# Moving two passes over the feed-forward weights into two later stages of a layer kernel

## The edit

Both weight passes lose their stage. The weights are cut into 320 pieces of 128x512, 20 for each of the 16 chunks.

- The abs pass goes into the projection stage: the sync queue issues a chunk's 20 loads behind that chunk's transposed loads, into four buffers, and VectorE sums them after the previous chunk's scan. The thresholds are formed after the last scan.
- The sign pass goes into the second normalisation: VectorE makes the signs of 20 pieces after a chunk's rows; TensorE transposes and ScalarE copies them there. ScalarE's queue issues the loads of the next chunk's pieces between its copies, into 22 buffers.
- To make room in PSUM, `ps_hT` shrinks from two tiles of 2048 to two of 1024, and each 128 rows of the second normalisation run as two halves.
- The transposed loads of W no longer wait for the writes of the sign pass; those loads wait for the cast alone.

```diff
+        PW = 512 if C % 512 == 0 else C
...
+        def wave(k):
+            return range(k * PPC, min((k + 1) * PPC, NPIECE))
...
 # projection stage, sync queue
                                 transpose=True).then_inc(d_xnT4[k % 3], 16)
+                        for ip in wave(k):
+                            _w(sync, v_abs, ip - 3)
+                            w = pieces[ip][3]
+                            rinc(sync.dma_start(out=wslab[:, ip % 4, 0:w],
+                                                in_=piece_src(ip)), d_wf, ip)
...
 # projection stage, VectorE
+                    def abs_seg(vector, k):
+                        for ip in wave(k):
+                            rwait(vector, d_wf, ip)
+                            kind, a, b, w = pieces[ip]
+                            dst = (acc_fc[:, ip:ip + 1] if kind == "fc"
+                                   else acc_pj[:, ip - NFCP:ip - NFCP + 1])
+                            vector.tensor_reduce(
+                                out=dst, in_=wslab[:, ip % 4, 0:w], axis=AX.X,
+                                op=ALU.add, apply_absolute_value=True).then_inc(v_abs, 1)
+
                     vcnt = stats_seg(vector, 0, vcnt)
+                    abs_seg(vector, 0)
                     for k in range(1, NCH):
                         vcnt = stats_seg(vector, k, vcnt)
                         scan_seg(vector, k - 1)
+                        abs_seg(vector, k)
                     scan_seg(vector, NCH - 1)
...
 # second normalisation, buffers
-                ps_hT = [sp7.enter_context(nc.psum_tensor(f"ps_hT{i}", [128, 2048], F32))
+                wslab2 = sb7("wslab2", [128, 22, max(PW, PWP)], F32)
+                nbs2 = sb7("nbs2", [128, 2, max(PW, PWP)], BF16)
+                ssl2 = sb7("ssl2", [128, 2, max(PW, PWP)], BF16)
+                ps_hT = [sp7.enter_context(nc.psum_tensor(f"ps_hT{i}", [128, 1024], F32))
                          for i in range(2)]
...
 # second normalisation, ScalarE (after the loads of x and the two square roots of chunk k)
+                        for idx, ip in enumerate(wk):
+                            if idx < len(wk1):
+                                s2_load(wk1[idx], k + 1)
+                            s2_evac(ip)
...
 # second normalisation, TensorE
-                            _w(tensor, v_out7, gt - 1)
-                            for ct in range(NG):
+                            for hf in range(2):
+                                _w(tensor, v_out7, 2 * gt + hf - 1)
+                                for ctl in range(NG // 2):
...
+                        for ip in wave(k):
+                            kind, a, b, w = pieces[ip]
+                            tensor.wait_ge(v_sg, 2 * ip + 2)
+                            for ctl in range(w // 128):
+                                t = cumt[ip] + ctl
+                                _w(tensor, s_ev2, t - 1)
                                 tensor.transpose(
+                                    ps_bf[t % 2][0:128, 0:128],
+                                    ssl2[:, ip % 2, ctl * 128:(ctl + 1) * 128],
+                                    idbf[:, :]).then_inc(p_tr2, 1)
...
 # second normalisation, VectorE
+                    for k in range(NCH):
+                        ln2_seg(vector, k)
+                        sign_seg(vector, k)
```

More of the change, by code:

```diff
@@ L143, in build_program, with piece_src @@
         g_xp8 = sem("g_xp8"); v_o8 = sem("v_o8"); d_out8 = ring("d_out8", 2)
+        PW = 512 if C % 512 == 0 else C
+        PWP = 512 if H % 512 == 0 else H
+        FCP = C // PW
+        PJP = H // PWP
+        NFCP = NH * FCP
+        NPJP = NC * PJP
+        NPIECE = NFCP + NPJP
+        TPPF = PW // 128
+        TPPP = PWP // 128
+        pieces = []
+        for i in range(NH):
+            for j in range(FCP):
+                pieces.append(("fc", i, j, PW))
+        for jj in range(NC):
+            for sub in range(PJP):
+                pieces.append(("pj", jj, sub, PWP))
+        cumt = [0]
+        for kind, a, b, w in pieces:
+            cumt.append(cumt[-1] + w // 128)
+        NTILE2 = cumt[-1]
+        PPC = -(-NPIECE // NCH)
+        def piece_src(ip):
+            kind, a, b, w = pieces[ip]
+            if kind == "fc":
+                return wfc_d[a * 128:(a + 1) * 128, b * PW:(b + 1) * PW]
+            return wpj_d[a * 128:(a + 1) * 128, b * PWP:(b + 1) * PWP]
+        def wave(k):
+            return range(k * PPC, min((k + 1) * PPC, NPIECE))
+        NW = -(-NPIECE // PPC)
+        FZ_TOTAL = 17
         with nc.Block() as block:
@@ L405, in build_program @@
                 nmrs1 = sb1("nmrs1", [128, TT1], F32)
+                wslab = sb1("wslab", [128, 4, max(PW, PWP)], F32)
+                acc_fc = sb1("acc_fc", [128, NFCP], F32)
+                acc_pj = sb1("acc_pj", [128, NPJP], F32)
                 ps_par = [sp1.enter_context(nc.psum_tensor(f"ps_par{i}", [128, 512], F32))
                           for i in range(4)]
+                ps_misc = sp1.enter_context(nc.psum_tensor("ps_misc", [128, 512], F32))
                 GP1 = 2 * NG
@@ L489, in _, with vst @@
                         scan_seg(vector, k - 1)
+                        abs_seg(vector, k)
                     scan_seg(vector, NCH - 1)
+                    fzc = [0]
+                    def vst(vec, f):
+                        _w(vec, fz, fzc[0])
+                        f().then_inc(fz, 1)
+                        fzc[0] += 1
+                    vector.wait_ge(v_abs, NPIECE)
+                    vst(vector, lambda: vector.tensor_reduce(
+                        out=red1[:, 0:1], in_=acc_fc[:, 0:NFCP], axis=AX.X, op=ALU.add))
@@ new lines, in _ @@
+                    fzc[0] += 1
+                    vst(vector, lambda: vector.tensor_reduce(
+                        out=tot1[0:1, 0:1], in_=ps_misc[0:1, 0:128], axis=AX.X, op=ALU.add))
+                    vst(vector, lambda: vector.tensor_scalar(
+                        out=tot2[0:1, 0:1], in0=tot1[0:1, 0:1],
+                        scalar1=1.0 / (H * C), scalar2=EPS, op0=ALU.mult, op1=ALU.max))
+                    fzc[0] += 1
+                    vst(vector, lambda: vector.tensor_copy(
+                        out=am_fc[:, 0:1], in_=ps_misc[0:128, 256:257]))
@@ new lines, in _ @@
+                    vst(vector, lambda: vector.tensor_scalar(
+                        out=thr_fc[:, 0:1], in0=am_fc[:, 0:1], scalar1=0.7,
+                        scalar2=None, op0=ALU.mult))
+                    vst(vector, lambda: vector.tensor_scalar(
+                        out=nthr_fc[:, 0:1], in0=thr_fc[:, 0:1], scalar1=-1.0,
+                        scalar2=None, op0=ALU.mult))
+                    vst(vector, lambda: vector.tensor_reduce(
+                        out=red1[:, 0:1], in_=acc_pj[:, 0:NPJP], axis=AX.X, op=ALU.add))
@@ new lines, in _ @@
+                    fzc[0] += 1
+                    vst(vector, lambda: vector.tensor_reduce(
+                        out=tot1[0:1, 1:2], in_=ps_misc[0:1, 0:128], axis=AX.X, op=ALU.add))
+                    vst(vector, lambda: vector.tensor_scalar(
+                        out=tot2[0:1, 1:2], in0=tot1[0:1, 1:2],
+                        scalar1=1.0 / (H * C), scalar2=EPS, op0=ALU.mult, op1=ALU.max))
+                    fzc[0] += 1
+                    vst(vector, lambda: vector.tensor_copy(
+                        out=am_pj[:, 0:1], in_=ps_misc[0:128, 256:257]))
@@ new lines, in _ @@
+                    vst(vector, lambda: vector.tensor_scalar(
+                        out=thr_pj[:, 0:1], in0=am_pj[:, 0:1], scalar1=0.7,
+                        scalar2=None, op0=ALU.mult))
+                    vst(vector, lambda: vector.tensor_scalar(
+                        out=nthr_pj[:, 0:1], in0=thr_pj[:, 0:1], scalar1=-1.0,
+                        scalar2=None, op0=ALU.mult))
+                    vst(vector, lambda: vector.tensor_scalar(
+                        out=amsq_pj[:, 0:1], in0=am_pj[:, 0:1], scalar1=am_pj[:, 0:1],
+                        scalar2=None, op0=ALU.mult))
@@ L492, in _ @@
+                    assert fzc[0] == FZ_TOTAL, fzc[0]
                 @block.scalar
@@ L555, in _ @@
                                 ins.then_inc(p_mm4, 1)
+                    tensor.wait_ge(d_prep, 48)
+                    tensor.wait_ge(v_prep, 1)
+                    tensor.wait_ge(fz, 1)
+                    tensor.transpose(ps_misc[0:1, 0:128], red1[:, 0:1],
+                                     id32[:, :]).then_inc(fz, 1)
+                    tensor.wait_ge(fz, 4)
+                    tensor.matmul(ps_misc[0:128, 256:257], ones_row[0:1, 0:128],
+                                  tot2[0:1, 0:1], start=True, stop=True).then_inc(fz, 1)
+                    tensor.wait_ge(fz, 9)
+                    tensor.transpose(ps_misc[0:1, 0:128], red1[:, 0:1],
+                                     id32[:, :]).then_inc(fz, 1)
+                    tensor.wait_ge(fz, 12)
```

(174 more changed lines are left out.)

222 lines of the change are left out of this document (7 added, 215 removed).

## What the kernel has to compute

```python
def ternarize_weight(w):
    abs_mean = jnp.maximum(jnp.mean(jnp.abs(w)), 1e-05)
    thr = 0.7 * abs_mean
    q = jnp.where(w > thr, 1, jnp.where(w < -thr, -1, 0))
    return q * abs_mean            # value of the straight-through form

def attn(x, W, b):                 # W is (4096, 2048)
    gates, values = jnp.split(jnp.einsum('btc,dc->btd', x, W) + b, 2, axis=-1)
    # hidden[t] = sigmoid(gates[t]) * hidden[t-1] + tanh(values[t])
    return associative_scan(scan_op, (sigmoid(gates), tanh(values)), axis=1)

def ffn(x, w_fc, w_proj):          # (5120, 2048) and (2048, 5120)
    h = jnp.square(jax.nn.relu(jnp.einsum('bsd,hd->bsh', x, ternarize_weight(w_fc))))
    return jnp.einsum('bsh,dh->bsd', h, ternarize_weight(w_proj))

x = x + layernorm(attn(layernorm(x), W, b))
x = x + layernorm(ffn(layernorm(x), w_fc, w_proj))
```

## The kernel as it stood

| what | value |
|---|---|
| time, median of 2 runs | 5949.79 us (5940.06 to 5959.53) |
| time of the profiled execution | 5397.34 us |
| its span, slowest core | 5395.8 us (all cores 5353.7 to 5395.8) |
| mean granted TensorE clock of that core | 0.911 of full speed |
| busy: TensorE matmul, VectorE, ScalarE | 69%, 25%, 23% |
| chain that ended last: TensorE, DMA, VectorE, ScalarE | 62%, 12%, 10%, 5% |

### One profiled run, no edit

The page is one execution under the profiler, slowest core; times in us unless marked ns, Lnnn a source line. Parts: engine busy times, 40 slices in busy tenths (PEclk is TensorE's granted clock), DMA queues, the critical chain, the costliest instruction groups (busy, mean ns, idle before and its releaser), DMA issues.

```text
span 5395.8 us, 57419 instructions; the slowest of 8 cores (5353.7 to 5395.8 us)
## 1 busy us (share of the span) xinstructions
PE 3723.3 (69%) x20742; PEld 2157.8 (40%) x20742; DVE 1334.6 (25%) x1862; ACT 1259.7 (23%) x2769; POOL 101.7 (2%) x140
## 2 busy tenths in 40 slices
PE   0003656158888889532696995977959969699697
PEld 0001222047777778432243442433424434344343
DVE  0456555023332232466103003011030020200202
ACT  0003656123333333100321302203113022030120
POOL 0000011000000000000000000000000000000000
PEclk9999999999999999656798997988979989899898
DMA  9887775822222222597755746557466475574653
GB/s 118 223 292 260 257 269 236 167 89 94 94 94 95 87 94 79 204 324 273 186 154 185 165 151 186 150 166 178 151 193 155 145 196 154 175 170 151 162 152 133
DMA packets 951872, 918.24 MB, mean 170 GB/s; under 512 B 878768, under 2 KB 878896, under 8 KB 887088
## 3 DMA queue, kind: packets, MB, share of 16 engines
q1 hardware_dynamic: 916656, 654.52, 42.1%
q0 software_dynamic: 21632, 192.95, 11.6%
q10 hardware_dynamic: 13312, 67.11, 3.8%
HBM read 704.76 MB, written 192.94 MB: 166 GB/s over the span
## 4 chain that ended last, share of the span: by engine, by line
PE 62%; DMA 12%; DVE 10%; ACT 5%; issue 5%; SPq 3%; another core or an unknown queue 2%; ACTq 0%; DVEq 0%; POOLq 0%
PE ps_pj L899 21%; PE ps_fc L887 20%; PE ps_par L550 15%; DMA x_sb<-x 3%; DMA sfc_sb<-sfcT_t 3%; DMA wslab<-wfc 3%; PE ps_bf L345 2%; PE ps_yT L910 2%; DVE st6c L46 2%; DMA wslab<-wpj 2%; PE ps_bf L353 2%; ACT stage_pj L374 2%; DVE st6a L46 1%; DVE out_sb L777 1%
## 5 line engine op out<-in xcount | busy, mean ns | idle before, releaser
L887 PE MATMUL ps_fc<-xn1T_sb,sfc_sb 128*128 128x512 bf16 x5120 | 1135.6, 386 | 298.1 <-DMA sfc_sb<-sfcT_t 283.0
L550 PE MATMUL ps_par<-xnT_sb,wt_sb 128*128 128x256 bf16 x8192 | 934.7, 279 | 296.0 <-ACT g_sb L520 148.2
L899 PE MATMUL ps_pj<-hfc_sb,spj_sb 128*128 128x512 bf16 x5120 | 1108.0, 379 | 15.5 <-ACT hfc_sb L818 15.5
L550 PEld LDWEIGHTS ps_par<-xnT_sb,wt_sb 128*128 128x128 bf16 x8192 | 819.4, 100 | 411.2 <-issue 299.9
L887 PEld LDWEIGHTS ps_fc<-xn1T_sb,sfc_sb 128*128 128x128 bf16 x5120 | 506.6, 99 | 925.3 <-issue 341.3
L899 PEld LDWEIGHTS ps_pj<-hfc_sb,spj_sb 128*128 128x128 bf16 x5120 | 500.8, 98 | 622.8 <-issue 22.0
L46 DVE BATCH_NORM_STATS2 st6c<-ps_yT 128x6 f32<-128x512 f32 x128 | 79.7, 686 | 2369.5 <-PE ps_yT L910 2369.5
L814 ACT ACTIVATE r_sb<-ps_fc,am_fc 128x512 f32<-128x512 f32 x320 | 219.8, 687 | 687.1 <-PE ps_fc L887 683.1
L476 DVE TENSOR_TENSOR_SCAN h_sb<-g_sb,carry,v_sb 128x256 f32<-128x256 f32 x224 | 168.3, 751 | 611.1 <-ACT v_sb L526 593.0
L826 ACT COPY y_sb<-ps_pj 128x512 f32<-128x512 f32 x128 | 74.9, 585 | 1041.3 <-PE ps_pj L899 1041.3
L224 PE MATMUL ps_misc<-id_sb,red 128*1 128x128 f32 x1 | 0.4, 373 | 459.5 <-DVE red L217 459.5
(11 more groups left out here) (76 smaller groups left out, 1619.4 us busy)
## 6 DMA issues: line engine op xcount, KB each, us to landing
sfc_sb<-sfcT_t SPq DMA_DIRECT2D x320, 512.0 KB, 4.6
spj_sb<-spjT_t SPq DMA_DIRECT2D x128, 1280.0 KB, 6.4
wslab<-wfc SPq DMA_DIRECT2D x80, 1024.0 KB, 5.7
wslab<-wpj SPq DMA_DIRECT2D x32, 2560.0 KB, 10.4
x_sb<-x SPq DMA_DIRECT2D x16, 2048.0 KB, 7.7
h_t<-h_sb POOLq DMA_DIRECT2D x16, 2048.0 KB, 6.7
x_sb<-x ACTq DMA_DIRECT2D x16, 2048.0 KB, 12.5
htin_sb<-h_t SPq DMA_DIRECT2D x16, 2048.0 KB, 14.2
```

The costliest lines, as they stand in the source:

```text
L550: ins = tensor.matmul(pp[:, 0:CH1], wt_sb[:, ct, col0:col0 + 128], xnT_sb[:, k % 3, ct, :], start=(ct == 0), stop=(ct == NC - 1))
L887: ins = tensor.matmul(ps_fc[gh % 2][:, 0:CH2], sfc_sb[:, gh % 3, ct, :], xn1T_sb[:, q % 2, ct, :], start=(ct == 0), stop=(ct == NC - 1))
L899: ins = tensor.matmul(ps_pj[gc % 2][:, 0:CH2], spj_sb[:, gc % 2, ht, :], hfc_sb[:, ht, :], start=(ht == 0), stop=(ht == NH - 1))
```

## Measured

The edit cost 6.5% of the run time.

| | before | after |
|---|---|---|
| undisturbed executions, us | 5398 to 5409 | 5754 to 5760 |
| ratio of these, after to before | | 1.0655, 95% interval 1.0639 to 1.0671 |
| median of all executions, us | 5501.22 | 5859.18 |
| profiled execution, us | 5397.34 | 5768.01 |
| its span, slowest core, us | 5395.8 | 5766.5 |

The kernel became 6.6% slower. The two timings of the kernel before that stood ahead of the prediction (5940 and 5960 us) lie 10% above its other executions at about 5400 us; some executions of either kernel ran longer with a lower granted clock on some cores, and all that follows goes by executions without this ("undisturbed").

A forecast was written before the change was run, and what follows sets the result against it. The prediction had TensorE waiting for VectorE and ScalarE in the projection and a DMA 82% busy in the second normalisation. Its terms, -800 + 370 + 590 = +160 us, added to the timed figure, gave 6110 us, range 5740 to 6380.

The forecast's parts named there:

- The gain: Start of the kernel: with both weight passes moved away, roughly 800 us leave the path before the first projection.
- The step that the projection needs only the cast of W: First projection's start: cast about 180 us, then the same 140 us, so about 320 us instead of about 1118 us.
- forecast +370 us: Projection stage: the absolute sums and their loads add 23 us a chunk, 16 times.
- sums standing right before the statistics: Projection chunk: the absolute sums lengthen in full the hole in which TensorE waits for VectorE and ScalarE.
- The sums' own 12 us: Projection chunk: twenty 512-wide reductions on VectorE take about 12 us, from 2.286 us for a 128x2048 one.
- the term for four loads in flight and the x load behind them: Projection chunk: few loads in flight and the late x load (landing 7.8 us) bring the sums to 23 us.
- forecast +590 us: Second normalisation: growth by the signs' traffic (about 21 us a chunk), tiles (32 us) and later x load (about 5 us).
- The step that 80 tiles at 0.4 us add 32 us to each chunk: Second normalisation: the sign pass's 80 tiles a chunk at 0.4 us each add 32 us, in 16 chunks.
- ScalarE issues the next x load only after its copies: Second normalisation: this late load and half-size PSUM buffers that cut the overlap cost about 5 us more a chunk.
- The faster ending that the prediction named: Sums cost only 190 us, second stage moves 220 MB in 795 us (455 more); kernel about 5800 us; no separate chance.
- forecast as unchanged: Feed-forward block: TensorE's final stage was claimed to keep its length.
- The forecast time: Whole kernel: 6110 us, the difference of +160 us added to the timed figure; slower by over 2% given 0.49.

## Review

### Why the prediction was right, and where its terms were off

**The main cause.** The change lost because of where it put the abs pass: 20 reductions in one block between a chunk's last scan and the next statistics, fed through four buffers. A form of the changed kernel in which plain loads replace the transposed ones (it leaves the transposition out, so its results are not the layer's) took 5747 us. In that form, with the same reductions and the same bytes, but one or two pieces after each scan and their loads on GpSimd's queue instead of the sync queue, the projection stage took 1090 us instead of 1617, and the kernel 5218 to 5230 us: 3.6% faster than the kernel before (ratio 0.9644, 0.9613 to 0.9674) instead of 6.6% slower. With the block left in its place and its reloads left out, the stage took 1255 us. So 173 us of its growth are the sums standing in that place, and 362 us are waits for loads in the block. How much of the 362 us another queue alone would have saved was not measured; VectorE's waits for the x load issued behind the pieces, 73 us, are a part of it. VectorE was idle for most of the projection in the kernel before (busy 317 of 1083 us), yet this idle time is of two kinds: between two scans VectorE waits for TensorE, and after the last scan TensorE waits for VectorE.

**The gain (forecast 800 us, measured 818).** The step that the projection needs only the cast of W held: its first matmul moved from 1118.6 to 300.2 us.

**The projection (forecast +370 us, measured +527).** The step was right that sums standing right before the statistics lengthen the stretch in which TensorE waits in full, and its size was off: 23 us a chunk were forecast, 32.9 measured (527 / 16). The sums' own 12 us were about right: with the reloads left out and the sums kept, the stage was 173 us longer than in the kernel before, 11 us a chunk. Too low was the term for four loads in flight and the x load behind them, about 11 us a chunk: with the reloads left out the stage fell by 362 us, 23 us a chunk. VectorE was idle 292 us for pieces and 73 us for x. The first four pieces are there when the last scan ends; the next ones can be loaded only as buffers come free, and at that very moment the chunk's scan result (2 MB) starts on its way to DRAM. In the first block of sums, which has no such write beside it, the refills took 3.5 to 4.5 us on the chain; in the next two blocks the first refill took 9.9 and 10.1 us and the later ones 3.8 to 4.9 us. No run left the write out, so that it is the write stays argued. The Trainium skill says in "Trainium Kernel Development and Optimization", section "Key Constraints", that DMAs from all queues run on the same 16 DMA engines and interleave; the 10.1 us beside 3.8 to 4.9 us fit that. The pieces had also become small: the profile's page gives 5.7 us from issue to landing for the 1024 KB loads before (two buffers), and 4.3 us for the 256 KB loads after (four buffers), a quarter of the bytes in three quarters of the time. The Trainium skill says in "DMA: Bandwidth & Descriptors", section "Measured (HBM→SBUF, 128 partitions, SWDGE, issued from GpSimd)", that DMAs should be batched to 1 MiB or more to reach 75% of the peak rate. These two landings, of loads from the sync queue, agree with it in direction; no run changed the size alone.

**The second normalisation (forecast +590 us, measured +646).** The size was near, and the steps held in the main. The step that 80 tiles at 0.4 us add 32 us to each chunk held: the signs fill 30 us of every chunk behind the chunk's own rows, 480 us in all. The step "ScalarE issues the next x load only after its copies" held too, and here the term was too small: 5 us a chunk were set for it and the half-size buffers, but VectorE waited 95 us for x, 6 us a chunk, and another 30 us for the first chunk's pieces. With that load moved ahead of the copies alone, the stage fell from 983 to 907 us. Taking the signs' work away did not give its time back: with the transposes and copies left out, the comparisons cut to a single column each and all loads and writes kept, the stage still took 916 us, because the loads then go out in one burst ahead of the x load, for which VectorE waited 240 us. What both together would give is open. The faster ending that the prediction named, this stage at 795 us, was reached by neither run.

**What did not count.** The mean granted clock fell from 0.911 to 0.814 of full speed, and in the projection from 0.93 to 0.79, means over its two levels of 1.2 and 2.4 GHz. It explains nothing of that stage's loss: its matmuls took 934 us before and 932 us after. The feed-forward block, forecast as unchanged, was 16 us longer; the runs do not show why.

**The level, and luck.** The forecast time was built on two timings at 5950 us, about 10% above the undisturbed time; its difference, +160 us, has to be compared with the measured +371 us of span. The direction was right and the size less than half, mostly for the waits for loads in the projection. That the measured 5754 to 5760 us still lie inside the forecast 5740 to 6380 us, at their lower end, is luck: a level some 550 us too high and a change 211 us too small partly cancelled.

### What to carry to other kernels

Idle time of an engine is free only where nobody waits for that engine: put extra work into the waits that the engine's in-order stream already has (after each scan), not as a block in front of the step that the next stage waits for. Where such work needs loads, ask what its refills meet at that moment and what stands behind them in the same queue; spread over the chunk and on another queue, the same loads were nearly free here (7 us). When a stage takes up both work and traffic from elsewhere, remove each alone before saying which one holds it, and look whether the removal lets something run together that stood apart: here the work had kept the loads apart.

### What the runs showed of the hardware that was not expected

- A queue's loads can hold the engine that issues them. With nothing pacing them, 18 loads of 256 KB on ScalarE's queue took 26.9 us to issue, 1.5 us each, although their buffers were free within 3.5 us. The profile puts 481 us that ScalarE sat idle before its square roots down to issuing; between the copies of the changed kernel one such issue took 0.33 us.
- 84 MB of loads from GpSimd's queue, spread over the projection, cost it 7 us in all (1090.0 against 1082.6 us), although VectorE read the pieces all the while; each issue kept GpSimd busy 0.54 us.
